# A gated grid convolution: a gate product moved inside a bank, another order at the start, and two thirds of an image in one transfer

### What does this kernel compute?

```python
g = group_norm(x, 32 groups, eps=1e-5)               # mean and variance of an image's group
y = sigmoid(relu(mean_of_pixels(g) @ w_fc1.T) @ w_fc2.T)   # one gate for each channel
xw = (g * y) @ gcn_w                                 # over the channels, for each pixel
agg[p] = sum of xw[src] * dinv[src] * dinv[p]        # src: pixel p itself, the one above, the one to the left
out = x + agg + gcn_b                                # dinv = 1 / sqrt(number of sources)
```

### What was edited?

The product for the gate of the next image goes from behind both products of the first bank of chunk 8 to between them. At the start, the five loads of parameters become one, GpSimd does the first row of an image before its other edges (for the first image as soon as half a third is there), and VectorE waits until the first image's top third is complete before it starts on the second image. From the third image on, thirds 1 and 2 of an image are loaded in one transfer; for every image but the last they are also stored in one, which is issued where third 2 was stored before, after the first square of the next image's period.

```diff
         def wait_x(engine, t, j):
-            engine.wait_ge(x_in[t % SLOTS][j], 16 * (t // SLOTS + 1))
+            if in_thirds(t) and j:
+                engine.wait_ge(x_in_third[t][j - 1], 16)
+            elif j:
+                engine.wait_ge(x_in[t % SLOTS][1], 16 * (t // SLOTS + (0 if in_thirds(t % SLOTS) else 1)))
+            else:
+                engine.wait_ge(x_in[t % SLOTS][0], 16 * (t // SLOTS + 1))
...
-            def load(t, j):
+            def load(t, part):
                 if t >= SLOTS:
-                    sp.wait_ge(out_stored[j], 16 * (t - SLOTS + 1))
...
+                    sp.wait_ge(out_stored[part], 16 * (t - SLOTS + 1))
+                first, n = (0, TPIX) if part == 0 else (TPIX, 2 * TPIX)
+                sp.dma_start(x_third(t, 0, first, n), x_dram[t, :, first:first + n]).then_inc(x_in[t % SLOTS][part], 16)
...
-            for dst, src in ((fc1, fc1_dram), (fc2, fc2_dram), (gcn_w, gcn_w_dram), (gcn_b, gcn_b_dram), (eye, eye_dram)):
-                sp.dma_start(dst[:, :], src).then_inc(params_in, 16)
-            for n in range(THIRDS, IMAGES * THIRDS):
-                load(n // THIRDS, n % THIRDS)
+            sp.dma_start(params[:, :], params_dram).then_inc(params_in, 16)
+            for j in range(THIRDS):
+                load_third(1, j)
+            for t in range(2, IMAGES):
+                load(t, 0)
+                load(t, 1)
...
+            def store_rest(t):
+                for q in third_at(t, 1) + third_at(t, 2):
+                    wait_taken(act, t, q)
+                if t:
+                    act.wait_ge(out_stored[1], 16 * t)
+                act.dma_start(out_dram[t, :, TPIX:PIX], x_third(t, 1, 0, 2 * TPIX)).then_inc(out_stored[1], 16)
...
                 if t:
-                    store(t - 1, 2)
+                    store_rest(t - 1)
                 take(t, 0)
...
                     if later:
                         square(t + 2, 0)
-                    store(t, 1)
                     scale_weights(t + 1)
...
             def edges_of_x(t):
                 if t == 0:
                     pool.wait_ge(first_rows_in, 16)
-                for j in range(THIRDS):
-                    wait_x(pool, t, j)
+                else:
+                    wait_x(pool, t, 0)
+                    pool.wait_ge(edge_steps, done)
...
+                nc.gpsimd.tensor_scalar(row_15[:, :], row, 1.5, 0.0, ALU.mult, ALU.add).then_inc(edge_steps, 1)
...
+                ends(t)
+                wait_x(pool, t, 0)
...
             scale_gate(0)
+            dve.wait_ge(s_ready[0], S_STEPS[0])
             add_up(1, 0)
...
                     last = nc.tensor.matmul(bank, w_scaled[t % 2][:, :], s_third(t, j, pixel, BANK), ...)
+                    if (q, b, 0) in after:
+                        after[q, b, 0]()
                     if how == MIXED:
                         last = nc.tensor.matmul(bank, w_plus_eye[t % 2][:, :], x_third(t, j, pixel, BANK), ...)
...
-                    if (q, b) in after:
-                        after[q, b]()
+                    if (q, b, 1) in after:
+                        after[q, b, 1]()
...
-                    after[8, 0] = lambda: mix_gate(t + 1)
+                    after[8, 0, 0] = lambda: mix_gate(t + 1)
```

More of the change, by code:

```diff
@@ L11, with gated_grid_gcn @@
 HID = CH // SQUEEZE
-def gated_grid_gcn(nc, x_dram, fc1_dram, fc2_dram, gcn_w_dram, gcn_b_dram, mean_mix_dram, eye_dram, out_dram):
+def gated_grid_gcn(nc, x_dram, params_dram, mean_mix_dram, out_dram):
     fp32 = mybir.dt.float32
@@ L80, in gated_grid_gcn @@
         junk = sb("junk", [CH, HPIX], bf16)
-        gcn_w = sb("gcn_w", [CH, CH])
+        params = sb("params", [CH, 4 * CH + 1])
+        gcn_w, fc1, fc2, eye = (params[:, n * CH:(n + 1) * CH] for n in range(4))
+        gcn_b = params[:, 4 * CH:4 * CH + 1]
         w_scaled = [sb(f"w_scaled{n}", [CH, CH]) for n in range(2)]
         w_plus_eye = [sb(f"w_plus_eye{n}", [CH, CH]) for n in range(2)]
-        eye = sb("eye", [CH, CH])
         mean_mix = sb("mean_mix", [CH, CH])
-        fc1 = sb("fc1", [CH, CH])
-        fc2 = sb("fc2", [CH, CH])
-        gcn_b = sb("gcn_b", [CH, 1])
         stats = sb("stats", [CH, IMAGES * STATS])
@@ L121, in gated_grid_gcn @@
         first_rows_in = sem("first_rows_in")
-        x_in = [[sem(f"x_in{n}_{j}") for j in range(THIRDS)] for n in range(SLOTS)]
+        x_in_third = [[sem(f"x_in_third{n}_{j}") for j in range(1, THIRDS)] for n in range(2)]
+        x_in = [[sem(f"x_in{n}_{part}") for part in range(2)] for n in range(SLOTS)]
         out_stored = [sem(f"out_stored{j}") for j in range(THIRDS)]
@@ L160, in gated_grid_gcn @@
         dve_took = sem("dve_took")
-        N_PARAMS = 5 * 16
         def x_third(t, j, first, n):
@@ L170, in x_rows, with in_thirds @@
             return x_third(t, 0, row * W, n * W).rearrange("p (r w) -> p r w", w=W)
+        def in_thirds(t):
+            return t < 2
         def wait_x(engine, t, j):
-            engine.wait_ge(x_in[t % SLOTS][j], 16 * (t // SLOTS + 1))
+            if in_thirds(t) and j:
[4 more added lines that the diff above has]
+                engine.wait_ge(x_in[t % SLOTS][0], 16 * (t // SLOTS + 1))
         def s_third(t, j, first, n):
@@ L213, in _, with load_third @@
         def _(sp):
-            def load(t, j):
+            def load_third(t, j):
+                sp.dma_start(x_third(t, j, 0, TPIX), x_dram[t, :, j * TPIX:(j + 1) * TPIX]).then_inc(
+                    x_in_third[t][j - 1] if j else x_in[t % SLOTS][0], 16)
+            def load(t, part):
                 if t >= SLOTS:
-                    sp.wait_ge(out_stored[j], 16 * (t - SLOTS + 1))
-                sp.dma_start(x_third(t, j, 0, TPIX),
-                             x_dram[t, :, j * TPIX:(j + 1) * TPIX]).then_inc(x_in[t % SLOTS][j], 16)
+                    sp.wait_ge(out_stored[part], 16 * (t - SLOTS + 1))
+                first, n = (0, TPIX) if part == 0 else (TPIX, 2 * TPIX)
+                sp.dma_start(x_third(t, 0, first, n), x_dram[t, :, first:first + n]).then_inc(x_in[t % SLOTS][part], 16)
             FIRST = TPIX // 2
@@ L222, in _ @@
             sp.dma_start(x_third(0, 0, FIRST, TPIX - FIRST), x_dram[0, :, FIRST:TPIX]).then_inc(x_in[0][0], 16)
-            load(0, 1)
-            load(0, 2)
-            for dst, src in ((fc1, fc1_dram), (fc2, fc2_dram), (gcn_w, gcn_w_dram), (gcn_b, gcn_b_dram), (eye, eye_dram)):
-                sp.dma_start(dst[:, :], src).then_inc(params_in, 16)
-            for n in range(THIRDS, IMAGES * THIRDS):
-                load(n // THIRDS, n % THIRDS)
+            load_third(0, 1)
+            load_third(0, 2)
+            sp.dma_start(params[:, :], params_dram).then_inc(params_in, 16)
[4 more added lines that the diff above has]
+                load(t, 1)
         @block.scalar
@@ L283, in scale_weights @@
                     act.wait_ge(chunk_mixed, (t - 1) * CHUNKS)
-                nc.scalar.activation(w_scaled[t % 2][:, :], gcn_w[:, :], ACT.Identity,
+                nc.scalar.activation(w_scaled[t % 2][:, :], gcn_w, ACT.Identity,
                                      scale=of(scale, t)).then_inc(w_ready, 1)
@@ L289, in take_bias @@
                 nc.scalar.activation(of(bias, t), mixed(t, MIXED_BIAS), ACT.Identity, scale=3.0,
-                                     bias=gcn_b[:, :]).then_inc(bias_ready, 1)
+                                     bias=gcn_b).then_inc(bias_ready, 1)
             def seed(t, q):
@@ L310, in store @@
                         wait_taken(act, t, q)
-                    if t and part == 0:
+                    if t and j < 2 and part == 0:
                         act.wait_ge(out_stored[j], 16 * t)
@@ L326, in _ @@
             exp_gate(0)
-            act.wait_ge(params_in, N_PARAMS)
+            act.wait_ge(params_in, 16)
             scale_weights(0)
@@ L373, in _ @@
             act.wait_ge(out_stored[1], 16 * IMAGES)
-            act.wait_ge(out_stored[2], 16 * (LAST + PER_THIRD))
+            act.wait_ge(out_stored[2], 16 * PER_THIRD)
         @block.gpsimd
@@ L388, in edges_of_x @@
                 e, r = edge[t % 2], top[t % 2]
+                row = x_third(t, 0, 0, W)
+                done = EDGE_STEPS * t
                 if t == 0:
                     pool.wait_ge(first_rows_in, 16)
-                for j in range(THIRDS):
-                    wait_x(pool, t, j)
+                else:
+                    wait_x(pool, t, 0)
+                    pool.wait_ge(edge_steps, done)
                 if t >= 2:
                     pool.wait_ge(s_ready[1], (t - 1) * S_STEPS[1])
[L395 to L398, removed]
+                nc.gpsimd.tensor_scalar(row_15[:, :], row, 1.5, 0.0, ALU.mult, ALU.add).then_inc(edge_steps, 1)
+                nc.gpsimd.tensor_scalar(r[:, 0, 0:1], row[:, 0:1], 3.0, 0.0, ALU.mult, ALU.add).then_inc(edge_steps, 1)
+                pool.wait_ge(edge_steps, done + 1)
```

(43 more changed lines are left out.)

### What does the profiler show before the change?

The page is one execution under the profiler, slowest core; times in us unless marked ns, Lnnn a source line. Parts: engine busy times, 40 slices in busy tenths (PEclk is TensorE's granted clock), DMA queues, the critical chain, the costliest instruction groups (busy, mean ns, idle before and its releaser), DMA issues.

```text
span 754.3 us, 7893 instructions
## 1 busy us (share of the span) xinstructions
PE 706.0 (94%) x1788; PEld 316.7 (42%) x1788; DVE 703.8 (93%) x748; ACT 657.0 (87%) x1022; POOL 351.5 (47%) x549
## 2 busy tenths in 40 slices
PE   2499999999999999999999999999999999999996
PEld 0244444444444444444444444444444444444442
DVE  5689999999999999999999999999999999999994
ACT  6579999989999988999998999998999998999971
POOL 2715543455543455543355443355553355554350
PEclk9999999999999999999999999999999999999998
DMA  8989999999999999999999999999999999998647
GB/s 349 429 340 396 420 424 413 422 421 429 411 427 411 426 429 413 410 427 411 429 425 405 427 413 429 423 423 423 408 426 404 428 428 410 426 422 348 251 196 307
DMA packets 28991, 302.85 MB, mean 402 GB/s; under 512 B 3344, under 2 KB 3984, under 8 KB 4624
## 3 DMA queue, kind: packets, MB, share of 16 engines
q1 hardware_dynamic: 14688, 151.26, 48.9%
q10 hardware_dynamic: 14256, 151.07, 47.5%
HBM read 151.32 MB, written 150.99 MB: 401 GB/s over the span
## 4 chain that ended last, share of the span: by engine, by line
PE 86%; issue 6%; ACT 4%; DMA 2%; ACTq 2%; SPq 1%; DVE 0%; DVEq 0%
PE ps L682 64%; PE ps L685 18%; DMA x_slots<-in_x 2%; PE ps_gate L663 2%; PE ps_mean L644 1%; ACTq L314 1%; ACT w_scaled L284 1%; ACT junk L251 1%; ACT expz L276 1%; PE ps_gate L658 1%; PE ps_gate L653 0%; SPq L226 0%; ACT expz L278 0%; DVE x_slots L532 0%; ACTq L312 0%
## 5 line engine op out<-in xcount | busy, mean ns | idle before, releaser
L682 PE MATMUL ps<-s_ring,w_scaled 128*128 128x512 f32 x1152 | 547.0, 603 | 6.7 <-issue 6.7
L251 ACT ACTIVATE junk<-x_slots,shift 128x1536 bf16<-128x1536 f32 x192 | 300.3, 1564 | 4.5 <-DMA x_slots<-in_x 1.2
L682 PEld LDWEIGHTS ps<-s_ring,w_scaled 128*128 128x128 f32 x1152 | 210.0, 191 | 224.1 <-issue 224.1
L303 ACT ACTIVATE x_slots<-ps,bias 128x1024 f32<-128x1024 f32 x189 | 208.0, 1101 | 21.5 <-PE ps L682 14.7
L510 DVE TENSOR_TENSOR s_ring<-s_ring,x_slots 128x1425 f32<-128x1425 f32 (+2 forms) x96 | 214.1, 2230 | 0.1
L499 DVE SCALAR_TENSOR_TENSOR s_ring<-x_slots 128x2976 f32<-128x2976 f32 x64 | 211.4, 3303 | 2.3 <-DMA x_slots<-in_x 2.1
L685 PE MATMUL ps<-x_slots,w_plus_eye 128*128 128x512 f32 x372 | 189.9, 592 | 0.0
L532 DVE SCALAR_TENSOR_TENSOR x_slots<-ps,bias,x_slots 128x1024 f32<-128x1024 f32 x99 | 126.5, 1279 | 10.8 <-PE ps L682 10.8
L436 POOL TENSOR_TENSOR s_ring<-s_ring,edge 128x64 f32<-128x64 f32 x32 | 13.4, 418 | 223.4 <-DVE s_ring L510 223.4
L519 DVE SCALAR_TENSOR_TENSOR s_ring<-x_slots 128x3072 f32<-128x3072 f32 x32 | 107.4, 3355 | 0.8 <-PE ps L682 0.4
L685 PEld LDWEIGHTS ps<-x_slots,w_plus_eye 128*128 128x128 f32 x372 | 70.7, 190 | 89.0 <-issue 89.0
(11 more groups left out here) (53 smaller groups left out, 333.2 us busy)
## 6 DMA issues: line engine op xcount, KB each, us to landing
x_slots<-in_x SPq DMA_DIRECT2D x95, 1536.0 KB, 11.2
out<-x_slots ACTq DMA_DIRECT2D x95, 1536.0 KB, 11.5
x_slots<-in_x SPq DMA_DIRECT2D x2, 768.0 KB, 5.6
out<-x_slots ACTq DMA_DIRECT2D x3, 512.0 KB, 5.4
fc<-in_fc SPq DMA_DIRECT2D x2, 64.0 KB, 11.7
mean_mix<-in_mean_mix ACTq DMA_DIRECT2D x1, 64.0 KB, 5.1
gcn_w<-in_gcn_w SPq DMA_DIRECT2D x1, 64.0 KB, 11.1
eye<-in_eye SPq DMA_DIRECT2D x1, 64.0 KB, 12.4
```

Of the source, the lines that this page charges most:

```text
L251: nc.scalar.activation(junk[:, :], x_third(t, 0, h * HPIX, HPIX), ACT.Square, bias=of(shift, t), accum_out=stat(t, SQUARES + h)).then_inc( ...
L303: nc.scalar.activation(x_chunk(t, q), ps_chunk(q), ACT.Identity, bias=of(bias, t)).then_inc(act_took, 1)
L682: last = nc.tensor.matmul(bank, w_scaled[t % 2][:, :], s_third(t, j, pixel, BANK), start=how != SEEDED, stop=how != MIXED, skip_group_chec ...
```

### How long did it take before?

| | |
|---|---|
| median time | 755.24 us |
| the profiled execution's own time | 756.14 us |
| its span | 754.3 us |
| TensorE busy | 706.0 us (94%) |
| VectorE busy | 703.8 us (93%) |
| ScalarE busy | 657.0 us (87%) |
| GpSimd busy | 351.5 us (47%) |
| moved by DMA | 302.85 MB, mean 402 GB/s |
| TensorE waiting for w_scaled ahead of the bias product | 17.2 us, 31 times |
| ScalarE waiting for the gate product | 26.5 us, 32 times |

### Did it help?

Slower: a run takes 2.2% more time than it did.

The changed kernel takes 772.73 us (median of six runs, 766.69 to 776.49) against 755.23 us: a ratio of 1.0225, interval 1.0179 to 1.0271. Its runs spread over 10 us, those of the kernel before over 1.2 us. The profiled execution, the slowest of the six, has a span of 774.6 us against 754.3 us.

A forecast was written before the change was run, and what follows sets the result against it. TensorE, busy 22.08 of 22.60 us per image, was taken as the bound, with VectorE and DMA within a few tenths. 755.2 - 14 (gate product) - 5.5 (start) + 1.5 (end) = 737 us, range 731 to 745.

The forecast's parts named there:

- in the middle the slots should cover the later release: Image loop between start and end: slots should absorb the later release of merged stores; no time was booked for it.
- The rival in the forecast: Longer slot hand-over between store and load leaves holes in full DMA engines: 405 GB/s, about 771 us; chance of slower 0.04.
- The gate product, booked at 14 us: Steady images: earlier gate product ends TensorE's 0.52 us wait for w_scaled; 0.45 booked, 31 x 0.45 = 14 us less.
- the 424 GB/s that the forecast started from: Steady part of the kernel before: DMA engines already full, share 1.01, at this rate.
- a window of 22.60 us for an image: Steady part of the kernel before: time taken by every image, with TensorE busy for 22.08 us of it.
- The start, booked at 5.5 us: VectorE held until GpSimd's top-row operations finish: some 0.3 us each, first main product near 26.5 instead of 32.22.
- The end, booked at 1.5 us more: Merged stores: thirds 1 and 2 of last but one image leave later, last stores queue behind 3 MB; 1.5 us more.

### Why was the prediction wrong?

**The outcome and its cause.** 737 us was forecast, 772.7 measured. The cause is the merged transfers, through one reader: a sum over one row, which VectorE does early and which then waits for a load. With each third moved by itself again and all else as changed the kernel took 740.7 us, and with the merged transfers kept and only VectorE's row sum put off by half an image it took 744.4 us. With that sum late, thirds and merged transfers differ by 1.0 us; with it early, by 32.0 us.

**The step that failed: "in the middle the slots should cover the later release".** The forecast booked nothing for the merged transfers between the start and the end. Four slots look like ample room, but the room of a slot is counted from the issue of its store to its first reader. That reader is a sum over one row of image t+3, 0.35 us long, which VectorE does in the period of image t, ahead of its part of the chain to the gate of image t+1. In the trace of the kernel before, the store of a first third was issued at 202.03 us and the reader ran at 230.74: 28.7 us of room, with 11.5 + 11.2 us of median store and load in it. Six us were spare, and the timeline had that to be read. The merged load puts 3 MB ahead of the next first third in its queue, and the median load of a third moved alone went from 11.2 to 18.8 us. With 10.7 us for its store that makes 29.5 us, more than the room. The Trainium skill, "DMA: Bandwidth & Descriptors", section "Queues, rings and completion order", says that each engine consumes the descriptors of a ring in ring order. The trace fits this: the 3 MB issued at 415.58 us landed at 428.39, the third issued behind them at 420.61 landed at 439.82. With the loads alone merged the kernel took 764.8 us, 24 us over thirds; merging the stores too cost the other 8.

**How the late loads became 32 us.** VectorE waited for that sum 28.9 us where two rows are summed at once and 11.2 us where one is, 5.7 us of this at the start, so 34.4 us in the image loop; with thirds it was 11.4 + 6.8 - 5.4 = 12.8 us. The hidden product, the first of the two tiny products for the next image's gate, stands behind that sum: TensorE waited for its input 31.0 us instead of 8.6, which is 22.4 us more. The rest is TensorE's clock. It stood idle for 3.10 us ahead of one hidden product, was at 0.50 (1.2 GHz) from 139 to 143 us, and a pair of passes took 2.06 us there instead of 1.02 to 1.10. From the second image on the trace has six such stretches, 30.7 us in all, each next to an idle time of 1.9 to 5.1 us; with thirds it has none. TensorE's busy time is 718.2 us against 704.3 us with thirds, 13.9 us more for the same products. The two make 36.3 us, beside 36.1 us between the two profiled spans.

**The rival in the forecast.** It named the longer hand-over of slots, a mean of 405 GB/s and about 771 us; 406 GB/s and 772.7 us were measured. It got 0.04 for slower, and no room was worked out for it. Its mechanism was half right: the hand-over is the cause, but a low rate of full engines is not. With the same transfers and the sum late the rate was 418 GB/s from 100 to 300 us, so the low rate is what the stalls leave, and that its time came so close is luck. Its 18.87 MB for an image is twice what an image moves: 302.82 MB over 32 images is 9.46 MB each, and the 23.3 us belong to 9.44 MB. Nor are long rows slow: the same waits with each third a transfer of its own still took 769.8 us.

**The gate product, booked at 14 us.** The forecast was that, moved between the two products of its bank, it would end TensorE's wait for the scaled weights. That mechanism was right: the exponential came ahead of VectorE's take, and the 0.52 us of idle time before the bias product went. With thirds it measured 8.3 us (749.0 us with the old place, 740.7 with the new). The term was too large, as the row sum took part of it back: with the move TensorE's wait for the scaled weights fell from 17.2 to 1.5 us, but its wait for `pooled`, behind that sum, rose from 0.5 to 8.6. The room shrank by less than 1 us (27.9 against 28.7), but the median store went from 11.5 to 15.1 us. At the 424 GB/s that the forecast started from, the 9.44 MB of an image take 22.3 us, an estimate, where it counted on 22.15; with thirds the thirty images took 22.2 on average. That the full engines set this limit is argued and was not tested by itself. The forecast also took a window of 22.60 us for an image; from bias product to bias product it is 22.49.

**The start, booked at 5.5 us.** VectorE was to wait until GpSimd had done its two operations on the first image's top row. These fell from 3.29 and 3.46 us to 0.26 and 0.38, and the first main product started at 25.34 us instead of 32.22 (its pairs took 2.04 us at first, as the clock was at 0.50 from 24 to 28 us). Timeline of the changed kernel:

```profile
24.63 0.26 POOL L451 COPY s_ring<-top 128x96 f32<-128x96 f32 x1
24.86 0.38 POOL L453 TENSOR_TENSOR s_ring<-s_ring,top 128x96 f32<-128x96 f32 x1
...
25.34 2.04 PE L704 MATMUL ps<-s_ring,w_scaled 128*128 128x512 f32 x2
```

The long ones ran beside VectorE's sums of x, the short ones did not. The Trainium skill, "SBUF — State Buffer", section "Who interferes with whom", says that a VectorE instruction with two inputs in SBUF contends with a GpSimd instruction that reads SBUF. The trace agrees. Start and parameters together are worth 6.8 us.

**The end, booked at 1.5 us more.** The last stores were to queue behind 3 MB. From the last bias product to the end it took 23.66 us instead of 23.35: 0.3 us.

**What stays open.** The stalls are irregular: the sum of two rows waited 12 times in 23, and the same load of a first third takes longer in one image than in the next. The trace shows part of a pattern. Behind the longest wait, of 5.35 us, the next first thirds landed 11.2, 6.4 and 2.6 us ahead of their reader, in images of 21.7 to 21.9 us, and the one after them was late again. So a stall gives room, which the short images use up. Why a single load takes longer was not tried.

### What carries over to other kernels?

Before a transfer in a ring of slots is made coarser, list every reader of the next content, the smallest first, and compare two spans of the trace: from the issue of the store to that reader, and the medians of store and load with what will stand ahead of them in their queues. A tiny operation that reads far ahead can hold up all that stands behind it on its engine and with it the whole chain; moving it cost little here (2.7 us with thirds) and made room for half an image. A gain that shortens the period asks the same bytes of the DMA engines in less time: here the room shrank by less than 1 us, but the median store took 3.6 us longer.

### What was not expected of the hardware?

Stalls of TensorE, one of them of 3.10 us, had a second price, products at 1.2 GHz behind them: 13.9 us more busy time in all. The busy share of the DMA engines told nothing of room: it was 1.00 to 1.01 at 406, 418, 421 and 428 GB/s alike. And TensorE's busy time was no floor for an image: 21.97 us of the 22.49 of an image in the kernel before, while undisturbed images of the changed one, with the same products, took 21.70 to 21.91 us.
